# Field turns of a second group placed nearer to their first use, and index rows loaded in one transfer per stream: an attentional factorization machine on eight cores

## The chip, the cores and the metric

One Trainium2 chip, all eight cores. The batch is cut into eight equal shares; each core runs the same program on its own 512 samples, with its own copy of the tables and weights, and the cores exchange nothing. The metric is the device time of one execution in microseconds, that of the slowest core.

## The reference

A sample has 40 fields, each an index into a table `V` of 100,000 rows of 64 numbers and into a table `lin` of single numbers. For all pairs of fields the two rows are multiplied, sent through a small attention network, and averaged by its softmax:

```python
linear_part = jnp.sum(lin_table[x], axis=1)
embd = V_table[x]                                              # (2048, 40, 64)
pw = embd[:, :, None, :] * embd[:, None, :, :]                 # (2048, 40, 40, 64)
h = jax.nn.relu(jnp.einsum('bijk,ka->bija', pw, W1) + b1)
scores = jnp.einsum('bija,ao->bijo', h, W2) + b2
probs = jax.nn.softmax(scores, axis=2)
weighted_embd = jnp.sum(jnp.sum(probs * pw, axis=2), axis=1)
return jax.nn.sigmoid(linear_part + weighted_embd @ Wf + bf)[:, 0]
```

## The kernel before, in words

**Work and order.** A core's 512 samples are two groups of 256; a group is two halves of 128 samples. Since the pair (i, j) scores as (j, i), 820 pairs of fields are done per group. The pairs of both groups are cut into 205 units of 1024 columns, and every engine walks through the units in the same order. Group 0 is walked as two streams of 64 samples a half, units 0 to 51.25 and 51.25 to 102.5; group 1 follows as one stream from unit 102.5 on. The first pair that needs a new block of four fields of group 1 (line 245, `field_block`) stands at units 102.5, 103.75, 107, 112.25, 119.5, 128.75, 140, 153.25, 168.5 and 169.75, for blocks 0 to 9 (from `runs_of`, lines 56 to 62).

**POOL** (lines 358 to 414) gathers the table rows: 160 indirect DMAs of 128 rows (line 403), eight to a block of four fields, group 0 first. A gather waits for the one two before it to land (line 397); a memset of a scratch tile (line 401) or the copying of a finished row of scores into a square table (`square_run`, lines 360 to 368) stands between two gathers. For gathers 44 to 61 of group 1 it is the copies. The gathers read their row numbers from `idx`, which starts with the index loads: SP's lines 340 to 343 and ACT's line 610. For group 0, `idx` holds each stream's rows twice, in the lower 64 partitions as they are, in the upper 64 shifted by one field.

**PE** (lines 416 to 506), in each unit u: first the turns planned for u, then `hidden(u)` (eight matmuls with W1, line 463), and after each odd unit the scores of two earlier units (eight matmuls, line 476). A turn transposes a tile through PSUM: a block of four gathered fields (`fields`, line 429; it waits for the block's gathers to land, line 427), a block of scores (`block`, line 433), or tiles for the dot products of the fields (`part`, line 450, and `gram`, line 438). PE works in program order, so a turn that waits holds up all units behind it.

**ACT** (lines 508 to 626) empties what was turned (field blocks to `et`, line 515), and does the relu of each unit (line 622). **DVE** (lines 628 to 757) makes the products of the pairs, up to six units ahead of PE (line 643, `RING`), from `et`: for group 0 one factor lies in PSUM, for group 1 both lie in SBUF. A product waits for its field block to be emptied (line 640); ahead of a block's first product stands a small reduction that waits for that block's gathers (line 632). Softmax steps for group 0 begin at unit 160.

**Plan.** All turns are placed by unit, by hand: `FIELDS_AT` (line 47) gives the unit of each field turn, `PARTS_AT` and `GRAM_AT` (lines 50, 51) those of the Gram tiles; score blocks follow from `BLOCKS` (lines 199 to 204): those in question stand at units 99, 131 and 163. The turns are sorted by unit (line 207); field and Gram turns take two PSUM banks alternately (lines 213 to 216), and a part takes both (line 227). Semaphore values are counted from that order (line 233), so they follow the table. Parts of group 0 stand at units 150 to 155, its Gram turns at 156 to 165, parts of group 1 at 166 to 171; ACT scales the tile for a part one unit earlier, from `et`, for which all field blocks of that group must be emptied (line 570).

Of the kernel before, what the change touches and what calls it, by code (L numbers as in the profile page):

```python
# [12 lines left out]
P = 128  # L13
BANK = 512
HALVES = 2
# [9 lines left out]
CELL = 64  # L25
# [18 lines left out]
GRAM_ROWS = 12  # L44


FIELDS_AT = ((0, 2, 8, 18, 32, 46, 50, 55, 63, 78), (90, 98, 100, 106, 111, 120, 130, 140, 151, 158))


PARTS_AT = (tuple(range(150, 156)), tuple(range(166, 172)))  # L50
# [18 lines left out]

def attentional_fm(nc, x_idx, lin_first, lin_last, W1, b1, W2, b2, Wf, bf, sorting, out):  # L70
    G, _, FH = x_idx.shape
    F = FH // HALVES
    K = W1.shape[0]
# [41 lines left out]
    with ExitStack() as ctx:  # L115
        def sb(name, shape, dt=F32):
            return ctx.enter_context(nc.sbuf_tensor(name, shape, dt))

        def sem(name):
            return ctx.enter_context(nc.semaphore(name))  # L120
# [11 lines left out]
        idx = sb("idx", [P, len(STREAMS), FH], I32)  # L132
# [33 lines left out]
        idx_loaded = [sem(f"idx_loaded{i}") for i in range(len(STREAMS))]  # L166
# [32 lines left out]
        def turn_of_batch(n):  # L199
            return min(BASE[n + 1] + 3 + BASE[n + 1] % 2, NU)  # L200


        EVENTS = [(FIELDS_AT[g][i], ("fields", g, i)) for g in range(G) for i in range(NET)]
        EVENTS += [(turn_of_batch(n), ("block", n)) for n in range(NB)]
# [28 lines left out]
        def done(*use):  # L233
            return ORDER.index(use) + 1
# [20 lines left out]
        def block_of(u):  # L255
            return max(n for n in range(NB) if BASE[n] <= u)
# [9 lines left out]
        def seq_at(q):  # L266

            return LEAD + q + (GAP if q >= PAIRS else 0)

        def landing_of(number):  # L270

            if number < FREE * FPC * HALVES:
                i, r = divmod(number, FPC * HALVES)
                return landed_free[i], 16 * (r + 1)
            i, r = divmod(number - FREE * FPC * HALVES, FLIGHT)
            return landed[r], 16 * (i + 1)
# [28 lines left out]
        for number, part in enumerate(PARTS):  # L305
# [3 lines left out]
            (NU, n, what) for n in (5, 6, 7) for what in ("max", "below", "sum", "dots", "dot sum")  # L309
            if n > 5 or what not in ("max", "below")]  # L310
        ORDER_SOFT = [(number, what) for _, number, what in STEPS]
        ORDER_EXP = sorted(range(len(PARTS)), key=lambda n: (PARTS[n].exp, n))
        assert len(set(ORDER_SOFT)) == len(ORDER_SOFT) == 5 * len(PARTS)
# [12 lines left out]
        def last_unit(run):  # L326

            g, f, a, n, q = run
            return (q + n - 1) // UNIT if g else (STARTS[1] + q + n - 1) // CELLS
# [6 lines left out]
        @block.sync  # L336
        def _(sp):


            sp.dma_start(idx[0:CELL, 0, :], x_idx[0, 0:CELL, :]).then_inc(idx_loaded[0], 16)  # L340
            sp.dma_start(idx[0:CELL, 1, :], x_idx[0, CELL:P, :]).then_inc(idx_loaded[1], 16)
            sp.dma_start(idx[CELL:P, 1, 0:FH - HALVES], x_idx[0, CELL:P, HALVES:FH]).then_inc(idx_loaded[1], 16)
            sp.dma_start(idx[:, 2, :], x_idx[1]).then_inc(idx_loaded[2], 16)
            sp.dma_start(ident[:], sorting).then_inc(id_loaded, 16)
            for h in range(HALVES):
                half = slice(K * h, K * (h + 1))
                sp.dma_start(w1[half, :], W1).then_inc(w_loaded, 16)
                sp.dma_start(b1_col[half, :], b1.rearrange("(a o) -> a o", o=1)).then_inc(w_loaded, 16)
                sp.dma_start(w2_col[half, :], W2).then_inc(w_loaded, 16)
                sp.dma_start(wf_col[half, :], Wf).then_inc(w_loaded, 16)  # L350
            sp.dma_start(b2_col[:], b2.rearrange("(a o) -> a o", o=1).to_broadcast([P, 1])).then_inc(w_loaded, 16)
            sp.dma_start(bf_col[:], bf.rearrange("(a o) -> a o", o=1).to_broadcast([P, 1])).then_inc(w_loaded, 16)

            sp.wait_ge(y_ready, 1)
            sp.dma_start(out.rearrange("(c p) -> c p", p=P), y_rows[:]).then_inc(stored, 16)
            sp.wait_ge(stored, 16)

        @block.gpsimd
        def _(pool):
            def square_run(run):  # L360
                g, f, a, n, q = run

                pool.wait_ge(emptied, done("block", block_of(last_unit(run))))
                at = seq_at(q)

                if n > 1:
                    nc.gpsimd.tensor_copy(square[:, g, :, a:f, f], seq[:, :, at:at + n - 1])  # L367
                nc.gpsimd.tensor_copy(square[:, g, :, f, a:f + 1], seq[:, :, at:at + n]).then_inc(squared, 1)  # L368

            def square_rectangle(n):  # L370

                first, end = max(RECT, BASE[n]), BASE[n + 1]
                pool.wait_ge(emptied, done("block", n))
                rows = slice(first - RECT, end - RECT)
                for h in range(HALVES):
                    pairs = seq[:, h, seq_at(UNIT * first):seq_at(UNIT * end)].rearrange("p (i j) -> p i j", j=UNIT)
                    nc.gpsimd.tensor_copy(square[:, 1, h, rows, EARLY:F], pairs)  # L377
                    ins = nc.gpsimd.tensor_copy(square[:, 1, h, EARLY:F, rows].rearrange("p j i -> p i j"), pairs)
                ins.then_inc(squared, 1)

            fill = 0
            for g in range(G):
                for r in range(FH):
                    number = FH * g + r
                    if r == 0:
                        pool.wait_ge(idx_loaded[2 * g], 16 if g else 32)
                    if g == 0 and r == FH // 2:
                        pool.wait_ge(idx_loaded[1], 32)

                    k, h = divmod(r, HALVES)  # L390
                    stream, column = (2, r) if g else (2 * k // F, 2 * HALVES * (k % (F // 2)) + h)
                    if g > 0 and r % (FPC * HALVES) == 0:

                        pool.wait_ge(turned, done("fields", g - 1, r // (FPC * HALVES)))
                        pool.wait_ge(lin_done, NET * (g - 1) + r // (FPC * HALVES) + 1)
                    if number >= FREE * FPC * HALVES + FLIGHT:
                        pool.wait_ge(*landing_of(number - FLIGHT))
                    if number >= FREE * FPC * HALVES and (g == 0 or r - 1 not in SQUARES_AT):
                        if fill:
                            pool.wait_ge(fills, fill)  # L400
                        nc.gpsimd.memset(filled[:], 0.0).then_inc(fills, 1)  # L401
                        fill += 1
                    nc.gpsimd.indirect_dma_start(  # L403
                        out=raw[:, r // HALVES, ROW * (r % HALVES):ROW * (r % HALVES + 1)], out_offset=None,
                        in_=(lin_first, lin_last)[r % HALVES],
                        in_offset=bass.IndirectOffsetOnAxis(ap=idx[:, stream, column:column + 1], axis=0)).then_inc(
                            landing_of(number)[0], 16)
                    if g > 0 and r in SQUARES_AT:
                        square_run(SQUARES[SQUARES_AT.index(r)])

            for run in SQUARES[len(SQUARES_AT):]:
                square_run(run)
            for n in range(NB - 4, NB - 1):
                square_rectangle(n)
# [94 lines left out]
        def _(act):  # L509
# [97 lines left out]
                    if PARTS[number].exp == u < NU:  # L607
                        exponential(number)

            act.dma_start(idx[CELL:P, 0, 0:FH - HALVES], x_idx[0, 0:CELL, HALVES:FH]).then_inc(idx_loaded[0], 16)  # L610

            act.wait_ge(warm_zero, 1)
            nc.scalar.activation(warm[:], warm[:], ACT.Exp)
# [174 lines left out]
```

## Time and profile before

| | us |
|---|---|
| median of three timed runs | 456.83 |
| lowest and highest of them | 444.68, 459.18 |
| the profiled execution | 446.88 |
| its span on the slowest core (core 0) | 445.2 |
| spans of cores 0 to 7 | 445.2, 441.2, 443.3, 438.4, 437.2, 437.9, 435.5, 438.3 |
| busy on core 0: PE, ACT, DVE, POOL | 372.3, 295.4, 292.3, 247.6 |

The profile records each instruction of each engine on each core; the span runs from a core's first to its last instruction, and the execution's own time holds that and what lies around it. A row of a timeline gives start, duration, engine, line, operation, tiles and count, and in brackets how long the engine had been idle and what ended that.

### The profile page before, as it was taken

Reading aid. Unit: us, or ns where it says so; the run is one execution under the profiler, and the core shown is the slowest. Engines: PE = TensorE matmul, PEld = TensorE weight load, DVE = VectorE, ACT = ScalarE, POOL = GpSimd, SP = SyncE. Lnnn points to the kernel's source line nnn. Section 1 sums busy time; section 2 is a strip of 40 time slices with the busy share of each in tenths; the row PEclk is TensorE's granted clock in tenths of the full one; section 3 lists DMA queues with packets and bytes.
Section 4 is the critical chain, followed back from the end, with each engine's and each line's share of the span. In section 5 each row is a group of like instructions: output and inputs, shape, how many; then the busy total and the mean of one; then the engine's idle time right before and its main releaser. Section 6 shows DMA issues by size and latency. Waiting matters only on the chain.

```text
span 445.2 us, 10803 instructions; the slowest of 8 cores (435.5 to 445.2 us)
## 1 busy us (share of the span) xinstructions
PE 372.3 (84%) x3685; PEld 118.4 (27%) x3685; DVE 292.3 (66%) x395; ACT 295.4 (66%) x367; POOL 247.6 (56%) x448
## 2 busy tenths in 40 slices
PE   0239789899999899999968998969998999999930
PEld 0111222222222122222212212245434553322210
DVE  0315849497798578777763875812648687559975
ACT  1025467777778677787654784756799978888641
POOL 4776767767777677767698998775005000030310
PEclk9999899999999899999996998988999899999995
DMA  2111011111111111111001001110000000000000
GB/s 31 24 19 23 16 19 24 19 19 22 20 21 19 25 18 21 21 18 17 14 16 19 14 13 19 18 23 5 1 2 1 3 4 2 1 1 0 1 1 0
DMA packets 6715, 6.23 MB, mean 14 GB/s; under 512 B 3972, under 2 KB 4104, under 8 KB 6664
## 3 DMA queue, kind: packets, MB, share of 16 engines
q0 software_dynamic: 5120, 5.34, 7.8%
q8 instruction: 31, 0.51, 0.5%
q1 hardware_dynamic: 1464, 0.21, 0.3%
q14 instruction: 20, 0.16, 0.1%
q10 hardware_dynamic: 80, 0.02, 0.0%
HBM read 5.55 MB, written 0.00 MB: 12 GB/s over the span
## 4 chain that ended last, share of the span: by engine, by line
POOL 31%; PE 26%; issue 21%; DMA 12%; DVE 5%; ACT 3%; POOLq 1%; DVEq 0%; ACTq 0%
POOL raw L403 21%; PE ps L463 11%; DMA raw<-lin_first,idx 7%; POOL filled L401 6%; PE ps L450 6%; PE ps L476 5%; DMA raw<-lin_last,idx 4%; POOL square L367 2%; PE ps L438 2%; POOL square L368 2%; DVE prod L652 1%; ACT gram L564 1%; ACT scaled L576 1%; DMA idx<-x_idx 1%; DVE square L678 1%
## 5 line engine op out<-in xcount | busy, mean ns | idle before, releaser
L622 ACT ACTIVATE hid<-ps,b_col 128x1024 f32<-128x1024 f32 x205 | 221.8, 1115 | 81.0 <-PE ps L463 69.2
L463 PE MATMUL ps<-prod,w 64*64 64x512 f32 x1640 | 218.9, 635 | 14.9 <-DVE prod L652 7.5
L652 DVE TENSOR_TENSOR prod<-et 128x1024 f32<-128x1024 f32 (+7 forms) x137 | 126.5, 960 | 62.5 <-PE ps L463 59.7
L652 DVE TENSOR_TENSOR prod<-et,ps 128x1024 f32<-128x1024 f32 (+14 forms) x177 | 123.8, 767 | 37.2 <-ACT et L515 21.1
L476 PE MATMUL ps<-hid,w_slot 128*32 128x512 f32 x820 | 111.4, 612 | 0.1
L403 POOL DMA_INDIRECT raw<-lin_first,idx x80 | 81.7, 1021 | 28.9 <-issue 22.3
L403 POOL DMA_INDIRECT raw<-lin_last,idx x80 | 80.0, 1000 | 24.7 <-issue 21.8
L463 PEld LDWEIGHTS ps<-prod,w 64*64 64x64 f32 x1640 | 53.6, 137 | 130.9 <-issue 127.2
L367 POOL COPY square<-seq 128x2 f32<-128x2 f32 (+34 forms) x77 | 26.4, 343 | 84.0 <-ACT seq L540 83.8
L401 POOL MEMSET filled<- 128x256 f32 x115 | 36.7, 319 | 20.6 <-DMA raw<-lin_first,idx 7.8
L429 PE MATMUL ps<-ident,raw 128*128 128x128 f32 x80 | 15.0, 318 | 32.8 <-DMA raw<-lin_last,idx 31.0
L476 PEld LDWEIGHTS ps<-hid,w_slot 128*32 128x32 f32 x820 | 16.5, 108 | 86.9 <-issue 86.8
L450 PE MATMUL ps<-scaled,et 64*40 64x40 f32 x1024 | 28.0, 280 | 7.8 <-ACT et L515 2.3
L515 ACT COPY et<-ps 128x512 f32<-128x512 f32 x20 | 11.7, 586 | 34.3 <-PE ps L429 19.3
L450 PEld LDWEIGHTS ps<-scaled,et 64*40 64x40 f32 x1024 | 26.2, 195 | 18.5 <-issue 18.4
L368 POOL COPY square<-seq 128x2 f32<-128x2 f32 (+19 forms) x80 | 26.2, 329 | 0.0
L429 PEld LDWEIGHTS ps<-ident,raw 128*128 128x128 f32 x80 | 9.8, 159 | 50.4 <-issue 50.4
L564 ACT COPY gram<-ps 104x480 f32<-104x480 f32 (+1 forms) x24 | 11.1, 515 | 11.8 <-PE ps L450 9.5
L681 DVE TENSOR_REDUCE den<-square 128x20 f32<-128x800 f32 (+3 forms) x8 | 7.9, 987 | 15.1 <-ACT square L589 15.1
L377 POOL COPY square<-seq 128x88 f32<-128x88 f32 (+2 forms) x6 | 5.2, 860 | 18.9 <-ACT seq L540 18.9
L576 ACT ACTIVATE scaled<-et,wf_col 128x480 f32<-128x480 f32 (+1 forms) x24 | 14.5, 658 | 0.0
L438 PEld LDWEIGHTS ps<-ident,gram 104*128 104x128 f32 x80 | 10.4, 201 | 14.9 <-issue 14.9
(45 smaller groups left out, 109.6 us busy)
## 6 DMA issues: line engine op xcount, KB each, us to landing
raw<-lin_first,idx POOLq DMA_INDIRECT x80
raw<-lin_last,idx POOLq DMA_INDIRECT x80
ident<-sorting SPq DMA_DIRECT2D x1, 64.0 KB, 2.1
idx<-x_idx SPq DMA_DIRECT2D x2, 20.0 KB, 3.0
idx<-x_idx SPq DMA_DIRECT2D x1, 40.0 KB, 2.9
w<-W SPq DMA_DIRECT2D x2, 16.0 KB
b_col<-b SPq DMA_DIRECT2D x2, 0.2 KB
w_col<-W SPq DMA_DIRECT2D x2, 0.2 KB
```

The costliest lines, as they stand in the source:

```text
L367: nc.gpsimd.tensor_copy(square[:, g, :, a:f, f], seq[:, :, at:at + n - 1])
L368: nc.gpsimd.tensor_copy(square[:, g, :, f, a:f + 1], seq[:, :, at:at + n]).then_inc(squared, 1)
L401: nc.gpsimd.memset(filled[:], 0.0).then_inc(fills, 1)
L403: nc.gpsimd.indirect_dma_start(out=raw[:, r // HALVES, ROW * (r % HALVES):ROW * (r % HALVES + 1)], out_offset=None, in_=(lin_first, lin_la ...
L429: mm = nc.tensor.transpose(ps[:, bank, P * j:P * (j + 1)], raw[:, FPC * i + j, 1:1 + HALVES * K], ident[:])
L438: mm = nc.tensor.transpose(ps[:, bank, P * j:P * j + GP], gram[0:GP, FPC * i + j:P * F:F], ident[0:GP, 0:GP])
L450: mm = nc.tensor.matmul(ps[at:at + F, TURN_BANKS[s], F * r:F * (r + 1)], samples_of(g, s)[half, :, b + r], scaled[half, n % 2, s, :, r], s ...
L463: mm = nc.tensor.matmul(ps[K * xy:K * (xy + 1), 2 * (u % 2) + h, :], w1[half, :], prod[half, u % RING, BANK * xy:BANK * (xy + 1)], start=T ...
L476: mm = nc.tensor.matmul(ps[32 * c:32 * c + 32, SCORE_BANKS[n % 2], :], w2_slot[:, 32 * t:32 * t + 32], hid[:, u % HRING, BANK * h:BANK * ( ...
L576: nc.scalar.activation(scaled[:, n % 2, s, :, 0:rows], samples_of(g, s)[:, :, b:b + rows], ACT.Identity, scale=wf_col[:, 0:1]).then_inc(sc ...
L622: nc.scalar.activation(hid[:, u % HRING, :], z, ACT.Relu, bias=b1_col[:, 0:1]).then_inc(hid_ready, 1)
L652: ins = nc.vector.tensor_tensor(ring[:, at:at + wide * n].rearrange("p (n c) -> p n c", c=wide), et[:, g, first + wide * a:first + wide * ...
```

## The change

The units of group 1's ten field turns change, from 90, 98, 100, 106, 111, 120, 130, 140, 151, 158 to 98, 101, 104, 109, 116, 125, 137, 149, 158, 163. The index rows of each of group 0's two streams come in one transfer on SP, whose source pattern names the 64 rows twice, the second time two numbers further, in place of two transfers each; one of the four was issued by ACT. The upper two columns of `idx`, which no gather of these streams reads, are no longer loaded in the lower half.

```diff
-FIELDS_AT = ((0, 2, 8, 18, 32, 46, 50, 55, 63, 78), (90, 98, 100, 106, 111, 120, 130, 140, 151, 158))
+FIELDS_AT = ((0, 2, 8, 18, 32, 46, 50, 55, 63, 78), (98, 101, 104, 109, 116, 125, 137, 149, 158, 163))
@@ block.sync
-            sp.dma_start(idx[0:CELL, 0, :], x_idx[0, 0:CELL, :]).then_inc(idx_loaded[0], 16)
-            sp.dma_start(idx[0:CELL, 1, :], x_idx[0, CELL:P, :]).then_inc(idx_loaded[1], 16)
-            sp.dma_start(idx[CELL:P, 1, 0:FH - HALVES], x_idx[0, CELL:P, HALVES:FH]).then_inc(idx_loaded[1], 16)
+            for stream in range(2):
+                twice = bass.AP(tensor=x_idx.tensor, offset=FH * CELL * stream, ap=[[HALVES, 2], [FH, CELL], [1, FH - HALVES]])
+                sp.dma_start(idx[:, stream, 0:FH - HALVES], twice).then_inc(idx_loaded[stream], 16)
             sp.dma_start(idx[:, 2, :], x_idx[1]).then_inc(idx_loaded[2], 16)
@@ block.gpsimd
                     if r == 0:
-                        pool.wait_ge(idx_loaded[2 * g], 16 if g else 32)
+                        pool.wait_ge(idx_loaded[2 * g], 16)
                     if g == 0 and r == FH // 2:
-                        pool.wait_ge(idx_loaded[1], 32)
+                        pool.wait_ge(idx_loaded[1], 16)
@@ block.scalar
-            act.dma_start(idx[CELL:P, 0, 0:FH - HALVES], x_idx[0, 0:CELL, HALVES:FH]).then_inc(idx_loaded[0], 16)
```

## Rows read from the trace of the kernel before

**Rows 1.** Spans of the two slowest cores: us, mean granted clock of TensorE.

```profile
core 0: 445.2 us, clock 0.955
core 1: 441.2 us, clock 0.961
```

**Rows 2.** Timeline of PE, core 0: start, us, what, count, idle before.

```profile
181.35 0.66 PE L429 MATMUL ps<-ident,raw 128*128 128x128 f32 x4
...
199.87 1.09 PE L463 MATMUL ps<-prod,w 64*64 64x512 f32 x8 [0.55 <-ACT hid L622]
...
235.34 1.08 PE L429 MATMUL ps<-ident,raw 128*128 128x128 f32 x4 [5.14 <-DMA raw<-lin_last,idx]
236.36 3.69 PE L463 MATMUL ps<-prod,w 64*64 64x512 f32 x16
...
259.49 1.09 PE L463 MATMUL ps<-prod,w 64*64 64x512 f32 x8 [0.97 <-ACT hid L622]
...
272.34 1.09 PE L429 MATMUL ps<-ident,raw 128*128 128x128 f32 x4 [2.15 <-DMA raw<-lin_last,idx]
...
283.10 1.95 PE L463 MATMUL ps<-prod,w 64*64 64x512 f32 x16
...
285.98 1.95 PE L463 MATMUL ps<-prod,w 64*64 64x512 f32 x16
```

**Rows 3.** Timeline of PE, core 1, units 90 to 153.

```profile
184.04 0.66 PE L429 MATMUL ps<-ident,raw 128*128 128x128 f32 x4
...
252.13 0.63 PE L429 MATMUL ps<-ident,raw 128*128 128x128 f32 x4 [3.80 <-DMA raw<-lin_last,idx]
...
281.46 1.95 PE L463 MATMUL ps<-prod,w 64*64 64x512 f32 x16
...
290.12 0.63 PE L429 MATMUL ps<-ident,raw 128*128 128x128 f32 x4 [0.58 <-ACT gram L564]
292.67 1.49 PE L450 MATMUL ps<-scaled,et 64*40 64x40 f32 x47 [1.92 <-ACT et L515]
...
304.04 2.48 PE L450 MATMUL ps<-scaled,et 64*40 64x40 f32 x95 [0.51 <-ACT gram L564]
```

**Rows 4.** Timeline of POOL, core 0, gathers of group 1.

```profile
232.62 0.97 POOL L403 DMA_INDIRECT raw<-lin_last,idx  x1 [0.16 <-issue]
...
237.60 0.97 POOL L403 DMA_INDIRECT raw<-lin_first,idx  x1 [0.36 <-issue]
...
256.68 2.03 POOL L403 DMA_INDIRECT raw<-lin_first,idx  x1
...
260.31 0.97 POOL L403 DMA_INDIRECT raw<-lin_last,idx  x1 [0.15 <-DMA raw<-lin_first,idx]
```

**Rows 5.** Timeline of POOL, core 3, first and seventh of a run of gathers.

```profile
228.83 0.97 POOL L403 DMA_INDIRECT raw<-lin_first,idx  x1 [0.15 <-issue]
...
246.82 0.97 POOL L403 DMA_INDIRECT raw<-lin_first,idx  x1 [0.15 <-issue]
```

**Rows 6.** Timeline of POOL, core 0, first gather.

```profile
5.46 1.10 POOL L403 DMA_INDIRECT raw<-lin_first,idx  x1 [4.76 <-DMA idx<-x_idx]
```

**Rows 7.** Timeline of POOL, core 1, first gather.

```profile
4.29 1.10 POOL L403 DMA_INDIRECT raw<-lin_first,idx  x1 [3.59 <-DMA idx<-x_idx]
```

**Rows 8.** Page, DMA: a queue's packets, MB, share; an issue's size, us to landing.

```profile
q1 hardware_dynamic: 1464, 0.21, 0.3%
...
idx<-x_idx SPq DMA_DIRECT2D x1, 40.0 KB, 2.9
```

**Rows 9.** Timeline of PE, core 0, behind the turns at units 18 and 50.

```profile
65.41 2.22 PE L463 MATMUL ps<-prod,w 64*64 64x512 f32 x16 [1.42 <-DVE prod L652]
...
116.18 0.65 PE L429 MATMUL ps<-ident,raw 128*128 128x128 f32 x4
116.77 1.95 PE L463 MATMUL ps<-prod,w 64*64 64x512 f32 x16
```

**Rows 10.** Timeline of PE, core 0, first part of group 1.

```profile
343.49 2.47 PE L450 MATMUL ps<-scaled,et 64*40 64x40 f32 x95 [1.70 <-ACT dot L555]
```

## The prediction

> **What bounds the kernel now.** Read the spans of the cores first [rows 1]: the program ends with its slowest core, so a change has to help core 0 (445.2 us), but also core 1 (441.2), which has less to gain, as will be seen. Then the timeline of PE in the stretch of the diff, units 90 to 165 [rows 2]. A pair of units takes 2.88 us there (283.10 to 285.98), 1.44 a unit, and PE has no idle time except at field turns: it stands 5.14 us ahead of the turn at unit 120 and 2.15 ahead of that at unit 140, each time until a gather has landed. Core 1 shows the same 3.80 ahead of unit 130 [rows 3]. After the long wait PE is also slow: the first two units take 3.69 us where a pair takes 1.95, at a lower granted clock [rows 2], 1.7 us more in that pair alone.
>
> Next, POOL, which issues the gathers. With DVE at rest, three gathers take 4.98 us, 1.66 each (232.62 to 237.60, [rows 4]). With DVE multiplying two SBUF operands all the time, six take 17.99 us on core 3, 3.00 each [rows 5]; on core 0 one takes 3.63, its issue 2.03 instead of 0.97 [rows 4]. So the gathers are no fixed clock: they hurry while PE stalls (DVE then stands too) and drag while PE runs. That feedback decides the size of the gain.
>
> **Later turns, the PE side.** Nothing is added or dropped: ten turns, ten evictions, in another place. On PE, a turn costs 0.59 us (116.18 to 116.77, [rows 9]). What moves is the unit at which PE first has to have a gather. I walk core 0 from its turn at unit 90 (181.35, [rows 2]) to unit 149, where block 7 now turns, with no stall: 59 units of 1.44 are 85.0; seven turns and two score-block turns of 0.59 are 5.3; the two waits for the relu behind score blocks are 0.55 and 0.97 [rows 2]; less 0.5, since 149 is odd and the scores come after it: 91.3, so unit 149 is reached at 272.7. The same walk from core 1's 184.04 [rows 3] gives 275.3. To unit 125 it is 54 us (35 units, five turns, one block, 0.55): 235.3 on core 0; to unit 137 about 254.8.
>
> **Later turns, the gather side.** Block 5's last gather was issued at 232.62 [rows 4] and released PE at 235.34 [rows 2], so 2.7 us after issue. Now the last two of its gathers come while DVE still multiplies, 3.0 instead of 1.66 each for about one of them more: 236.9, a wait of 1.6 at unit 125. For the next two blocks of eight gathers PE takes 19.4 and 17.9 us, 18.7 on average. DVE can't use all of it: with the field turned three units ahead of its first pair, and six buffers of products, it runs out of work some three units of PE's (4.3 us) ahead of the turn and gets the field after it; I estimate 5 us of rest a block. In a cycle of 18.7 + s, POOL then issues 13.7/3.0 + (5 + s)/1.66 gathers; that is eight at s = 0.7. So some 0.6 us of stall a block stays where gathers bind: 1.6 + 0.6 + 0.6 = 2.8 on core 0. Unit 149 is turned at 275.5 and multiplied from 276.1; before, unit 149 started at 285.98 + 0.94 (second of its pair), 286.9. Gain on core 0: 10.8 us. Core 1 has two to three microseconds in hand at each of these turns, and I charge it nothing: 275.9 against 281.46 + 0.94 = 282.4, a gain of 6.5.
>
> **Blocks 8 and 9.** Block 8 turned at unit 151, between two Gram parts that use both turn banks: 0.58 us wait for the bank, 0.63 of turn, 1.92 for the eviction [rows 3]. At 158 it stands among Gram turns, which take one bank each. The part behind it keeps only the usual 0.51 wait (304.04, [rows 3]): 2.6 us go. Given back: stretch 156 to 166 holds two field evictions on ACT instead of one, and ACT ends last there, since PE waits 1.70 us for it at the end of the stretch [rows 10]: 0.6. Net 2.0 on each core. All else, the end included, moves up unchanged.
>
> **DVE and ACT at the other turns.** Field blocks are now ready three units ahead instead of six to thirteen. In group 0 the turn at unit 50 stands 3.5 units ahead and the units behind it follow with no idle time [rows 9]: I take nothing. With a turn less than one unit ahead (unit 18) the wait was 1.42 [rows 9]; eight turns at that price are 11.4 us, and less than nothing isn't to be had.
>
> **Index transfers.** Two half loads on two queues (SP and ACT) become one load of 128 rows on SP; stream 1 saves one issue too, and what follows on SP (group 1's indices, the identity, the weights) moves up; it is needed past 16 us, so this is hidden. ACT's queue loses one issue, far ahead of its first eviction. What counts is the first gather: 5.46 on core 0, 4.29 on core 1 [rows 6, 7]. As bounds: group 1's load, 128 rows in one transfer, lands 2.9 us after issue [rows 8], so at about 4.0 here, ahead of what core 0 waited for: 0.9 earlier at best. At worst the rows go one after the other: 1,464 packets took 0.3% of sixteen engines' 445 us [rows 8], 14.6 ns each; 128 of them are 1.9 us later. All gathers and PE behind them shift by this, one for one. I take +0.5, the middle, for every core.
>
> The Trainium skill speaks against this part ("DMA: Bandwidth & Descriptors", section "Why a DMA increments its semaphore by 16 and not by 1"): a transfer runs on the largest number of engines, up to 16, that divides the outermost size of both access patterns. The new source pattern starts with a 2. By it two engines would carry 64 rows each, 0.9 us from the row above in place of 0.5, and the sum below would be 0.4 more; no row here shows which engine a packet took.
>
> **Sum.** Core 0: 445.2 - 10.8 - 2.0 + 0.5 = 432.9. Core 1: 441.2 - 6.5 - 2.0 + 0.5 = 433.2. Core 2 (443.3 before) waits for gathers as core 0 does and gains as much. Core 1 is the slowest; the profiled execution took 446.88 us, 1.7 more than its span, so 434.9. The three timed runs have their median at 456.83, from 444.68 to 459.18; the profiled one lies at their low end, and the sum is against it alone.
>
> **Rivals.** (a) *The gathers drag all the way.* If DVE's rests are too short to help, sixteen gathers at 3.00 [rows 5] are 48 us: block 7 lands at 283.3, unit 149 starts at 283.9, and core 0 gains 3.0 + 2.0 - 0.5: 440.7, with the launch 442.4. For it: PE no longer stops, and what fed the gathers was its stops. Against: DVE must wait in every block, as it did not before. This also is how the edit could fail to do what it says: stalls moved, not removed.
> (b) *Slower: POOL waits a whole product at every step.* Issue and two copies of each gather all pay as in the worst row; 3.63 us a gather [rows 4], 58 for sixteen: block 7 lands at 293.4, unit 149 starts at 294.0, 7.1 later than before; less 2.0, plus 0.5: 450.8 and 452.5 in all. It decides from 3.3 us a gather on. Against it: core 3 averaged 3.00 with DVE running, and a stalled PE stops DVE and so heals this.
> The Trainium skill has this as a rule ("SBUF — State Buffer", section "Who interferes with whom"): a DVE instruction with two SBUF inputs and a GpSimd instruction that reads SBUF exclude each other for the whole instruction. The trace agrees with an issue that takes 2.03 us beside group 1's products and 0.97 with DVE at rest [rows 4]; how often one meets the other is what (b) and the forecast differ in.
> (c) *DVE is late after each turn*, 1.42 us eight times: most of the gain goes, 445.0 to 446.3 in all, no change. Against it the turn at unit 50.
>
> **How the numbers follow.** Forecast (430 to 440) 0.58; (a) 0.22; (c) 0.09; (b) 0.06; a larger gain, if no stall stays and the clock never drops, 0.05 (under 430). About 2% is what a measurement of this kernel can tell from no change, 437.9 here. Faster by more: 0.58 + 0.05, less the forecast's part above 437.9, 0.61; within 2%: 0.33; slower: 0.06. The range takes in (a) and most of (c): 428 to 446. The likeliest one's own is 430 to 440.
>
> **What would show it.** In the changed profile: PE's waits for gathers in units 98 to 149 under 4 us on core 0, where two alone took 7.3; no slow pair behind them; unit 149 near 276; no wait for an eviction between the Gram parts of units 150 and 151; no wait for DVE at the units three behind a turn; first gather at 4.5 to 6; DVE at rest about 5 us in each block. Wrong would be: gathers of group 1 at 3 us throughout, with PE's wait at unit 149 over 8 us; a first gather past 7 us; or PE waiting for products behind the turns.

## The result and the profile after

The changed kernel took 440.68 us (median of 20 runs, 437.36 to 456.35) against 443.61 us before (20 runs beside them, 440.06 to 459.18); the ratio is 0.9923, 95% interval 0.9899 to 0.9947. It is faster by 0.8%, inside the 2% that the forecast counts as no change; the forecast, 434.9 us, lay 2.7% under the execution that it was worked out from. Ratios here and below, and the spans in the table of experiments, leave out disturbed runs, in which some cores end later than they otherwise do. The profiled executions differ by more than the medians: 446.88 before, 437.36 after, the lowest of its twenty.

The spans of the eight cores after the change come first.

```profile
core 0: 430.8 us, clock 0.981
core 1: 435.7 us, clock 0.965
core 2: 430.2 us, clock 0.981
core 3: 434.3 us, clock 0.963
core 4: 429.1 us, clock 0.967
core 5: 427.4 us, clock 0.967
core 6: 430.3 us, clock 0.966
core 7: 427.7 us, clock 0.980
```

Core 0, which set the end before [rows 1], lost 14.4 us; core 1 lost 5.5 and sets the end now. The upper four cores end at 428.4 (median), the lower four at 432.6.

The page's chain of work that ended last, by engine, after the change:

```profile
PE 70%; issue 12%; DVE 9%; ACT 7%; DVEq 0%; ACTq 0%
```

No POOL and no DMA is left in it; before, they were 31% and 12%. What remains is PE, and "issue", time in which an engine waits for nothing that the profile shows.

Next, the timeline of PE on core 0, from unit 90 to the first parts, as [rows 2] of before.

```profile
177.85 1.95 PE L463 MATMUL ps<-prod,w 64*64 64x512 f32 x16
...
189.34 0.66 PE L429 MATMUL ps<-ident,raw 128*128 128x128 f32 x4
...
232.25 0.66 PE L429 MATMUL ps<-ident,raw 128*128 128x128 f32 x4
...
252.20 0.66 PE L429 MATMUL ps<-ident,raw 128*128 128x128 f32 x4
...
272.51 0.63 PE L429 MATMUL ps<-ident,raw 128*128 128x128 f32 x4 [2.26 <-DMA raw<-lin_last,idx]
273.07 1.09 PE L463 MATMUL ps<-prod,w 64*64 64x512 f32 x8
```

The turns at units 98, 125 and 137 wait for nothing; the waits of 5.14 and 2.15 us are gone, and so is the slow pair behind the first (1.09 for a unit behind the wait of 2.26). One wait for a gather is left, 2.26 us at unit 149; nothing waits for DVE. Unit 149 is multiplied at 273.1.

The timeline of PE on core 1, which sets the end, from unit 90 to the parts of group 0, as [rows 3]:

```profile
184.49 1.95 PE L463 MATMUL ps<-prod,w 64*64 64x512 f32 x16
...
276.80 0.66 PE L429 MATMUL ps<-ident,raw 128*128 128x128 f32 x4
...
280.00 2.74 PE L450 MATMUL ps<-scaled,et 64*40 64x40 f32 x95 [0.53 <-ACT et L515]
...
289.46 2.45 PE L450 MATMUL ps<-scaled,et 64*40 64x40 f32 x92 [0.55 <-ACT gram L564]
292.20 0.38 PE L450 MATMUL ps<-scaled,et 64*40 64x40 f32 x4 [0.29 <-issue]
...
293.94 1.45 PE L450 MATMUL ps<-scaled,et 64*40 64x40 f32 x46 [0.41 <-ACT gram L564]
295.79 0.37 PE L450 MATMUL ps<-scaled,et 64*40 64x40 f32 x5 [0.41 <-issue]
296.56 1.26 PE L450 MATMUL ps<-scaled,et 64*40 64x40 f32 x43 [0.40 <-issue]
```

No gather holds PE up any more, and the eviction wait of 1.92 us between the parts [rows 3] is gone. But parts (96 short matmuls each, the last one 32) are cut by stops in the middle: the part at 293.94 runs 46 matmuls, stops for 0.41 us, runs 5, stops for 0.40, runs the rest.

Such stops are not new, and the forecast's own rows had one in view: the part of 292.67 in [rows 3] shows 47 matmuls, since it goes on behind two stops. Core 1 before:

```profile
294.55 0.40 PE L450 MATMUL ps<-scaled,et 64*40 64x40 f32 x6 [0.39 <-issue]
295.31 1.23 PE L450 MATMUL ps<-scaled,et 64*40 64x40 f32 x42 [0.35 <-issue]
```

Before, that core issued its last gather at 296.8 us, with 7 gathers beside the parts, and the four parts behind that one have no stop. With the change PE comes to the parts earlier, 11 gathers fall beside them, the last one at 302.8, and stops stand in the third, fourth and fifth part. In both kernels cores 4 to 7 show no such stop.

The view of one line's instructions shows it for all six parts at once; core 1 after the change first (idle time counts the rows of matmuls and those of weight loads):

```profile
L450 PE MATMUL ps<-scaled,et x512: 227/278/308, 280.0 to 306.7; 64*40 64x40 f32 x171
its engine sat idle before it (us, times) until:
  issue: 11.6, 15
  ACT gram L564: 1.4, 3
  ACT et L515: 0.5, 1
```

And core 7, the same six parts:

```profile
L450 PE MATMUL ps<-scaled,et x512: 256/278/302, 277.9 to 298.9; 64*40 64x40 f32 x171
its engine sat idle before it (us, times) until:
  issue: 6.8, 6
  ACT gram L564: 1.6, 3
```

One matmul lasts as long on both (median 278 ns). Six idle times for "issue" belong to the order of the work, on core 1 there are nine more (its four stops, on both kinds of rows, and one ahead of a part), and its parts take 26.7 us from first to last, core 7's 21.0. After the part with two stops PE is slow as well, as the windows of core 1 show (from, to, length, PE busy and its instructions, granted clock, DMA share, GB/s):

```profile
290.00:295.00 5.00, 4.29 (x134) 1.00 0.08 18
295.00:300.00 5.00, 4.20 (x70) 0.66 0.13 23
300.00:304.00 4.00, 3.76 (x98) 1.00 0.10 21
```

The W1 matmuls of one unit that fall into it take 2.43 us (seven rows from 297.68 on) where eight take 1.09. By units, counted from the first W1 matmul of unit 150 to that of unit 156, in the profiled executions:

| us | core 0 | 1 | 2 | 3 | 4 | 5 | 6 | 7 |
|---|---|---|---|---|---|---|---|---|
| before | 25.9 | 28.0 | 27.1 | 24.7 | 24.6 | 24.8 | 24.7 | 24.9 |
| after | 27.2 | 26.9 | 24.9 | 25.5 | 21.4 | 21.4 | 21.4 | 21.4 |

This is the place that the forecast missed: here the cores of one die gained 3.2 to 3.5 us, those of the other 2.2 at best, and two of them lost about one. The mean of cores 0 to 3 went from 26.4 to 26.1.

Last, the first gather on core 0 and core 1 [rows 6, 7]:

```profile
4.83 1.10 POOL L403 DMA_INDIRECT raw<-lin_first,idx  x1 [4.13 <-DMA idx<-x_idx]
```

```profile
4.84 1.10 POOL L403 DMA_INDIRECT raw<-lin_first,idx  x1 [4.14 <-DMA idx<-x_idx]
```

On all eight cores it is issued at 4.83 to 5.28 us.

### The profile page after: what moved, and what is told of

The parts are those of the page before. It is cut to its first block, busy times and chain, and to the rows that moved or that the text cites. A ratio compares the mean times of both kernels' runs of the same rounds, so it can differ in the third digit from the quotient of the medians.

```text
span 435.7 us, 10801 instructions; the slowest of 8 cores (427.4 to 435.7 us)
## 1 busy us (share of the span) xinstructions
PE 369.4 (85%) x3685; PEld 116.7 (27%) x3685; DVE 290.9 (67%) x395; ACT 296.4 (68%) x367; POOL 251.7 (58%) x448
## 4 chain that ended last, share of the span: by engine, by line
PE 70%; issue 12%; DVE 9%; ACT 7%; DVEq 0%; ACTq 0%
PE ps L463 40%; PE ps L476 19%; PE ps L450 6%; DVE prod L651 5%; PE ps L438 3%; ACT hid L621 3%; PE ps L429 2%; ACT gram L564 1%; ACT seq L547 1%; ACT scaled L576 1%; DVE square L682 1%; ACT square L589 1%; ACT et L515 1%; DVE square L677 1%; DVE num L685 1%
## 5 line engine op out<-in xcount | busy, mean ns | idle before, releaser
L463 PE MATMUL ps<-prod,w 64*64 64x512 f32 x1640 | 216.5, 620 | 19.2 <-DVE prod L651 12.0
L651 DVE TENSOR_TENSOR prod<-et 128x1024 f32<-128x1024 f32 (+7 forms) x137 | 124.3, 957 | 50.3 <-PE ps L463 28.1
L403 POOL DMA_INDIRECT raw<-lin_first,idx x80 | 83.4, 1042 | 28.0 <-issue 20.6
L403 POOL DMA_INDIRECT raw<-lin_last,idx x80 | 84.0, 1050 | 24.7 <-issue 22.4
L463 PEld LDWEIGHTS ps<-prod,w 64*64 64x64 f32 x1640 | 51.7, 133 | 136.5 <-issue 133.1
L367 POOL COPY square<-seq 128x2 f32<-128x2 f32 (+34 forms) x77 | 25.1, 326 | 73.3 <-ACT seq L540 73.1
L450 PE MATMUL ps<-scaled,et 64*40 64x40 f32 x1024 | 28.9, 277 | 7.7 <-ACT gram L564 3.5
L429 PE MATMUL ps<-ident,raw 128*128 128x128 f32 x80 | 14.0, 301 | 21.7 <-DMA raw<-lin_last,idx 21.7
L368 POOL COPY square<-seq 128x2 f32<-128x2 f32 (+19 forms) x80 | 25.5, 320 | 0.0
```

The costliest lines, as they stand in the source:

```text
L403: nc.gpsimd.indirect_dma_start(out=raw[:, r // HALVES, ROW * (r % HALVES):ROW * (r % HALVES + 1)], out_offset=None, in_=(lin_first, lin_la ...
L429: mm = nc.tensor.transpose(ps[:, bank, P * j:P * (j + 1)], raw[:, FPC * i + j, 1:1 + HALVES * K], ident[:])
L450: mm = nc.tensor.matmul(ps[at:at + F, TURN_BANKS[s], F * r:F * (r + 1)], samples_of(g, s)[half, :, b + r], scaled[half, n % 2, s, :, r], s ...
L463: mm = nc.tensor.matmul(ps[K * xy:K * (xy + 1), 2 * (u % 2) + h, :], w1[half, :], prod[half, u % RING, BANK * xy:BANK * (xy + 1)], start=T ...
L651: ins = nc.vector.tensor_tensor(ring[:, at:at + wide * n].rearrange("p (n c) -> p n c", c=wide), et[:, g, first + wide * a:first + wide * ...
```

## The experiments

The table gathers all comparisons of at least six executions; 4, 6 and 8, of two or one, stand in the text. In each, the cores of one die end later than the other's: cores 4 to 7 on chips A and B, cores 0 to 3 on C, D and E. So they stand as "later die" and "earlier die", the mean span of its four cores, median over the runs; "slowest" is the median of the slowest core's span. Numbers in brackets are those used in the expectations.

| kernel | ratio, interval | later die | earlier die | slowest |
|---|---|---|---|---|
| *chip A, before* | | 441.7 | 437.9 | 443.8 |
| (1) turns alone | 0.9893, 0.9823 to 0.9962 | 436.2 | 428.7 | 439.0 |
| (2) index alone | 1.0020, 0.9986 to 1.0053 | 442.3 | 438.4 | 444.3 |
| (3) blocks 0 to 7 alone | 0.9989, 0.9959 to 1.0020 | 441.3 | 436.0 | 443.9 |
| *chip B, before* | | 442.5 | 438.0 | 445.0 |
| (5) parts on every second unit | 0.9876, 0.9844 to 0.9908 | 437.4 | 432.3 | 440.2 |
| (7) blocks 8 and 9 alone | 0.9907, 0.9874 to 0.9940 | 439.1 | 435.0 | 440.6 |
| *chip C, before* | | 442.0 | 438.3 | 443.7 |
| (9) before, made 3.4 us late | 1.0038, 1.0006 to 1.0071 | 443.7 | 439.4 | 446.1 |
| (10) turns alone, made 3.4 us late | 0.9865, 0.9825 to 0.9906 | 435.9 | 432.3 | 438.5 |
| (11) the change | 0.9870, 0.9831 to 0.9910 | 435.8 | 430.0 | 439.6 |
| *chip D, before* | | 442.2 | 438.2 | 444.0 |
| (12) parts ten units later | 0.9936, 0.9913 to 0.9959 | 438.3 | 437.3 | 440.7 |
| *chip E, before* | | 442.4 | 438.4 | 443.9 |
| (13) as 12, softmax later too | 0.9743, 0.9712 to 0.9774 | 430.5 | 426.0 | 432.5 |
| (14) the change | 0.9904, 0.9871 to 0.9938 | 436.1 | 429.6 | 439.4 |

**(1) and (2): the two halves of the diff.** The table of turns alone, and the index transfers alone (the diff's other lines).

> The kernel before with the new units of the field turns alone, index loads as before. Theory A (the slowest core, 1, comes late to the turns for other reasons, has only some 5 us of stalls to lose, and the index load costs it 0.5 us): ratio to before 0.989 to 0.993, half a microsecond better than the whole change; core 1 or 3 slowest, first gather at 4.2 to 4.3 on most cores. Rival B (the index load is what helps, the turns give back what they save): ratio 0.997 to 1.003. Rival C (the index load costs much more than 0.5): 0.985 or less.

> The kernel before with the new index loads alone, field turns at their old units. Theory A: first gather between 4.8 and 5.3 us on every core, ratio 1.000 to 1.002, too small to measure. Rival B: 0.992 to 0.996. Rival C: 1.005 or more.

The turns carry all of the gain; (1) rests on three of its six executions, and its interval is wide. Index alone can't be told from no change.

**(3) Blocks 0 to 7 moved, 8 and 9 left at 151 and 158.**

```diff
-... (90, 98, 100, 106, 111, 120, 130, 140, 151, 158))
+... (98, 101, 104, 109, 116, 125, 137, 149, 151, 158))
```

> The kernel before with the new units for blocks 0 to 7 alone; blocks 8 and 9 stay at 151 and 158, index loads as before. Theory A, with the gain of block 8's move (3.3 us on cores 4 to 7) given back on the slow cores as gaps of issue among the Gram parts: the program is within 0.003 of the turns alone, while on cores 4 to 7 units 150 to 156 take 24.7 us again instead of 21.4. Rival D (the move of blocks 8 and 9 carries part of the gain on the slow cores too): 0.004 to 0.007 slower than the turns alone.

No gain. The timeline of PE on core 4, one of the later die, shows at the turn of block 8 where it went:

```profile
293.14 1.09 PE L429 MATMUL ps<-ident,raw 128*128 128x128 f32 x4 [8.51 <-DMA raw<-lin_last,idx]
```

PE came earlier to unit 151 and waited there for the eight gathers of block 8, 4.0 to 8.6 us on the eight cores. Theory A missed, and rival D has the direction: it is 0.0096 slower than the turns alone, more than the 0.004 to 0.007 that D had. What the first eight turns win is lost again unless block 8 moves too.

**(7) The counterpart: only blocks 8 and 9 moved.**

```diff
+... (90, 98, 100, 106, 111, 120, 130, 140, 158, 163))
```

> The kernel before with blocks 8 and 9 alone moved, to units 158 and 163; blocks 0 to 7 and the index loads as before. Theory A': the waits for gathers at units 111 to 140 stay, as in the kernel before; the parts lose the eviction between them, 3.3 us on the fast die and less than 1 on the slow one, which sets the end: ratio 0.996 to 1.000. Together with blocks 0 to 7 alone (0.999) that does not add up to the turns' 0.989, since each half waits where the other one would have moved. If it is blocks 8 and 9 that carry the whole gain (rival D): 0.987 to 0.992.

0.9907, against 0.9893 for all ten turns on another chip: these two turns alone bring some 3 us on each die, and 4.4 on the slowest core. Theory A' missed, rival D's range held.

**(4) and (6): the changed kernel without the gathers beside the parts.** In 4 the last sixteen gathers are left out; in 6 four memsets stand in place of each, so that POOL stays busy (15.0 of 20 us from 280 on, on core 1; 13.7 in the changed kernel). Both then compute the last two blocks of group 1 from rows of group 0, so the result is not the reference's.

```diff
...
+                    if g > 0 and r >= 8 * FPC * HALVES:
+                        continue
```

> The changed kernel without the last 16 gathers of group 1 (blocks 8 and 9 are turned from the rows that group 0 left in the buffer, so fields 32 to 39 of group 1 are wrong). Nothing is gathered while the Gram parts of units 150 to 155 run. Theory E (PE's gaps of issue in that stretch on cores 0 to 3 come from gathers beside it): units 150 to 156 take 21.4 to 22 us on all cores instead of 25 to 27 on cores 0 to 3, and these cores end 4 us earlier. Rival F (the gaps belong to the cores and their instruction stream): 25 to 27 us again on cores 0 to 3, ends unchanged.

> The changed kernel with the last 16 gathers replaced by four memsets each on POOL (fields 32 to 39 of group 1 are wrong): POOL is as busy as before, but nothing is gathered beside the Gram parts. If the gathers' transfers make PE's gaps of issue (theory E): units 150 to 156 take 21.4 us on all cores, as without the gathers. If POOL's own activity does it: 24 to 28 us on the slow die again.

4 measured 0.9724 (0.9654 to 0.9794), two executions, spans 426.8 to 431.1 in the profile; 6 took 431.69 us in one execution, spans 427.3 to 430.0. Units 150 to 156 took 21.3 to 21.5 us on all eight cores of both. The line of the parts in 4, on core 1, has no stops beyond the six:

```profile
L453 PE MATMUL ps<-scaled,et x512: 250/278/312, 280.0 to 300.9; 64*40 64x40 f32 x171
its engine sat idle before it (us, times) until:
  issue: 7.5, 6
  ACT gram L567: 1.6, 3
```

So the stops come with the gathers, not with POOL being busy with memsets, and so does most of the distance between the dies: against the turns alone on the same chip, 4 ends 6.6 us earlier on the later die (436.2 to 429.6) and 0.3 on the earlier (428.7 to 428.4).

**(5) Thinner: the parts of group 0 on units 150, 152 to 160**, Gram turns, group 1's parts and blocks 8 and 9 shifted to suit.

> The turns alone, with the six Gram parts of group 0 at every second unit (150 to 160) instead of 150 to 155; their Gram turns follow at 161 to 170, parts of group 1 at 171 to 176, their turns at 177 to 186, field blocks 8 and 9 at 162 and 165. The same instructions in another order. Theory E (on the slow die PE's instructions for a part arrive too late while gathers run; half as dense, they arrive in time): the gaps of issue among the parts go on that die, which ends 3 to 6 us earlier, the other die unchanged within 1; ratio to before 0.975 to 0.985. Rival F (the gaps belong to each part, however dense): no better than the turns alone, 0.987 to 0.993. Rival G (ACT, or a gather, is late in the new order): worse than the turns alone.

No better than the turns alone (rival F): from unit 150 to 190 the later die's cores took 107.3 to 112.5 us against 104.4 to 109.5 on the earlier, and every core of the later die still has stops in its parts, no core of the earlier. Gathers and parts still ran together, only for longer.

**(8) No gathers of group 1 at all**, with the changed kernel's turns and index.

> The changed kernel without any gather of group 1 (its fields are those of group 0): what PE needs when no gather is late or runs beside it after some 134 us. Theory E: the two dies end within 2 us of each other, units 78 to 90 and 150 to 156 take 17.2 and 21.4 us on every core, and the slowest core ends near 424 to 427. If the slow die is slow for a reason of its own: its cores stay 4 to 8 us behind and still show gaps of issue.

One execution, 453.99 us; the result is not the reference's. Cores 0 to 5 ended at 422.2 to 425.2, the last two later:

```profile
core 6: 437.2 us, clock 0.968
core 7: 452.3 us, clock 0.966
```

The expectation missed: cores 6 and 7 took 94.7 and 107.6 us from unit 2 to 50, where the others took 81.4 to 83.9, while group 0's gathers ran (core 7's units 18 to 32 took 32.1 us, core 0's 21.0). Why is not known; it was one execution. From unit 90 on all eight took the same time stage for stage. In this run all differences between cores arise while gathers run.

**(9) and (10): do waits for gathers swallow a late PE?** Unit 60's eight W1 matmuls run five times, so PE is 3.4 us late from there on, in the kernel before and in that with the turns alone.

```diff
-                for h in range(HALVES):
+                for h in [h for _ in range(5 if u == 60 else 1) for h in range(HALVES)]:
```

> The kernel before, with the eight matmuls of unit 60 done five times, which makes PE of every core about 3.8 us later from there on (the result is the same). Theory S (PE's waits for gathers at units 111 to 140 swallow lateness from earlier units, so that cores of unequal lateness leave them nearly together): the ends of the cores move by much less than 3.8, 0 to 1 us on the fast die and 1 to 2.5 on the slow one; ratio to before 1.002 to 1.006. Rival H (lateness runs through to the end): all cores 3.5 to 4 us later, ratio 1.008 or more.

> The turns alone, with the same 3.8 us of extra matmuls at unit 60. Theory S: with the turns nearer to their first use the waits are short, so the slow die's cores end 3 to 3.8 us later than with the turns alone, the fast die's 1 to 2.5 (its waits of some 2 us at units 125 and 149 still swallow a part); ratio to before 0.995 to 0.999 where the turns alone have 0.989. Rival H': the lateness is swallowed here as well, 0.989 to 0.992.

> The changed kernel once more, beside the other kernels and on the same chip. Theory A with the index load at 0.5 us: ratio to before 0.989 to 0.993, the fast die's cores some 9 us earlier at their ends, the slow die's 5 to 6.5, the slowest core of a run only 4 to 5. If the slowest core gained as much as the mean core, the ratio would be 0.983 or less.

Before, the 3.4 us cost 1.7 on the later die, 1.1 on the earlier and 2.4 on the slowest core: a PE that comes late waits less for the gathers. With the turns moved, the earlier die pays more of it (432.3 against 430.0 in 11, whose new index loads differ too), but the later die nothing (435.9 against 435.8): theory S had 3 to 3.8 there and missed. A reading that fits, and that was not taken further, is that the gathers still set the end there, no longer by a wait but by the parts they run beside (units 150 to 156 took 26.5 to 29.3 us on that die). 11 is the change once more, with the ends of the dies where they were expected.

**(12) and (13): the parts behind the gathers.** If the overlap costs, parts that start later are cheaper. 12 puts group 0's parts at 160 to 165 and everything of that kind ten units later; 13 also moves group 0's softmax. The index transfers are those of before in both.

```diff
-... (90, 98, 100, 106, 111, 120, 130, 140, 151, 158))
+... (98, 101, 104, 109, 116, 125, 137, 149, 159, 166))
-PARTS_AT = (tuple(range(150, 156)), tuple(range(166, 172)))
-GRAM_AT = (tuple(range(156, 166)), tuple(range(172, 182)))
+PARTS_AT = (tuple(range(160, 166)), tuple(range(176, 182)))
+GRAM_AT = (tuple(range(166, 176)), tuple(range(182, 192)))
...
-        PARTS = [Part(0, ((0, 10),), 3, 160, 161, 164, 172),
+        PARTS = [Part(0, ((0, 10),), 3, 160, 161, 164, 182),   (12)
+        PARTS = [Part(0, ((0, 10),), 3, 166, 167, 170, 182),   (13)
```

> The turns of the diff, but group 0's Gram parts stand at units 160 to 165 in place of 150 to 155, its Gram turns and group 1's behind them ten units later too, blocks 8 and 9 at 159 and 166, so that most of the parts of group 0 run after the last gathers (which ended near 303 us in the changed kernel). The half-density arrangement (5) helped nothing. Theory E (PE stands only where Gram parts and gathers run at the same time): on the cores of the slower die the parts of group 0, now units 160 to 166, take 22 to 24 us in place of 25 to 28 at units 150 to 156, the slowest core ends 2 to 3 us earlier than with the diff, ratio 0.980 to 0.986. Rival L (the die is late for another reason, or the Gram turns and softmax that now come ten units later lengthen the end by as much): parts at 25 us and more, or a longer stretch from unit 172 on; ratio 0.988 to 1.000.

12 missed by its own making. DVE's row on core 4, and what PE waits for behind it:

```profile
308.26 0.99 DVE L676 TENSOR_REDUCE mx<-square 128x20 f32<-128x800 f32 x1 [20.12 <-POOL square L368]
```

```profile
310.53 1.99 PE L463 MATMUL ps<-prod,w 64*64 64x512 f32 x8 [8.48 <-DVE prod L652]
```

Softmax steps stand at fixed units too. With the parts gone from ahead of it, unit 160 came before POOL had copied its squares, which stand behind its last gather; DVE works in order and kept the products back. All eight cores of the profile then ended within 3.1 us of each other: a wait that all share hides who was late.

> As (12), with the softmax steps of group 0 on DVE and ACT moved behind the parts as well: first at unit 166 in place of 160, the others alike. In (12) DVE stood 20 us at its maximum of unit 160 until POOL had copied the squares behind the last gather, and PE 7 to 8.5 us behind it; here that wait goes. Theory E (PE's gaps go with gathers beside the parts, and the slower die's lateness with them): units 160 to 166 at 21 to 23 us on all cores, ratio 0.978 to 0.986, the slowest core 2 to 4 us earlier than with the diff on the same chip. Rival L (the late die is late for another reason, or the softmax of group 0 now stands in the way of what comes at units 182 and on): ratio as with the diff, 0.986 to 0.995, with a longer stretch behind unit 172.

> The changed kernel once more, beside (13) on the same chip: 0.987 to 0.993 as in its two comparisons so far, the parts of group 0 at 21 to 22 us on one die and 25 to 28 on the other.

13 is the fastest kernel of the study with the right result: 434.53 us (6 runs) against 441.22 for the change and 446.22 before on that chip; ratio 0.9743 to before, faster than theory E's range, and 0.984 to the change. The dies in the profile:

```profile
die 0 (median of its cores): 432.3 us, clock 0.967
die 1 (median of its cores): 426.4 us, clock 0.964
```

PE on core 1, from the second part on; the last gather of this core was issued at 308.43 us:

```profile
302.58 2.44 PE L450 MATMUL ps<-scaled,et 64*40 64x40 f32 x91 [1.20 <-ACT gram L564]
305.37 0.40 PE L450 MATMUL ps<-scaled,et 64*40 64x40 f32 x5 [0.35 <-issue]
...
308.76 2.67 PE L450 MATMUL ps<-scaled,et 64*40 64x40 f32 x95
...
317.18 2.50 PE L450 MATMUL ps<-scaled,et 64*40 64x40 f32 x96
```

While gathers are still issued, a stop; behind them every part in one piece. Units 160 to 166 took 23.3, 24.7, 22.5 and 24.3 us on cores 0 to 3 and 21.8 to 21.9 on cores 4 to 7; from unit 162 on all eight agree within 0.1 us (units 162 to 164: 8.2 or 8.3). Theory E holds for the parts: those of group 0 lost time on the later die because gathers ran beside them. It does not account for the whole gain. The two kernels plan the same turns up to unit 149, and differ in their index transfers and in the order behind. From unit 137 to the end, the four cores of the later die took 174.0 us on the mean in 13 and 176.7 in 14, those of the earlier 171.4 and 172.1: 0.7 of the 2.7 us are common to both dies, and some 2.0 are left for the stops that went.

## Why the prediction missed, point by point

**The waits for gathers: right in sum, not in place.** The forecast left 2.8 us of stall on core 0 at units 125 to 149; the trace has 2.26, all at unit 149. From unit 90 to the turn at 149, without that wait, core 0 took 92.4 us (177.85 to 270.25) and core 1 92.3, where 91.3 was worked out. That core 0 multiplied unit 149 at 273.1 and not at 276.1 comes from its start, not from the turns: unit 90 stood at 177.85 there, against 181.35. (The 1.6 us at unit 125 should have been 1.4 by the forecast's own terms: 235.34 and 1.34 more are 236.7, not 236.9.) No wait for DVE followed a turn, so rival (c) falls.

**The gathers' pace: the picture right, the prices not.** In this timeline of POOL on core 0 the first three gathers come while DVE rests, the others while DVE multiplies:

```profile
249.16 0.97 POOL L403 DMA_INDIRECT raw<-lin_last,idx  x1 [0.15 <-issue]
250.71 0.97 POOL L403 DMA_INDIRECT raw<-lin_first,idx  x1 [0.16 <-issue]
252.41 0.97 POOL L403 DMA_INDIRECT raw<-lin_last,idx  x1 [0.32 <-issue]
...
260.37 1.78 POOL L403 DMA_INDIRECT raw<-lin_first,idx  x1
263.98 1.78 POOL L403 DMA_INDIRECT raw<-lin_last,idx  x1 [0.15 <-issue]
```

At rest they come every 1.5 to 1.7 us (1.66 in the forecast), beside the products here every 3.6, which was rival (b)'s price and not the forecast's 3.00. DVE's rests kept the sum the same: DVE waited 3.06 and 2.20 us at block 6's turn, 5.3 in all, where 5 was estimated. The Trainium skill ("SBUF — State Buffer", section "Who interferes with whom") has a DVE instruction with two SBUF inputs and a GpSimd instruction that reads SBUF exclude each other; the trace agrees in that an issue takes 1.78 us beside the products and 0.97 at rest.

**The index: right on core 1 alone, and too small to matter.** Core 1's first gather moved from 4.29 to 4.84, 0.55 later for the 0.5 charged on every core; core 0's came 0.6 earlier. By the Trainium skill ("DMA: Bandwidth & Descriptors", section "Why a DMA increments its semaphore by 16 and not by 1") two engines carry the new transfer, which by the forecast's estimate costs 0.4 more; the spread of the eight cores, 4.83 to 5.28, does not tell the two apart.

**Blocks 8 and 9: the step that failed.** "The part behind it keeps only the usual 0.51 wait: 2.6 us go. … Net 2.0 on each core." The eviction wait went as told, and the earlier die gained 3.2 to 3.5 us in units 150 to 156 and gave back 0.5 in units 160 to 166 (17.2 to 17.7 on all eight cores). (The 2.6 counts the turn's own 0.63 as gone, which only moved; the 0.5 is where it went.) But units 150 to 156 of the later die went from 24.7 to 28.0 us to 24.9 to 27.2: the parts there are broken by gathers that run beside them, and PE, which now came earlier, ran more parts beside gathers. The sum priced that at nothing, though [rows 3] shows a broken part; so the term of 2.0 on each core, with its premise that the part keeps only its usual wait, is what failed. From the start of unit 149 to the end, cores 0 and 1 gained 0.5 us in place of 2.0, the later die 0.9 on the mean, the earlier 2.5. Runs 4 and 6 show that the gathers are the cause. What the stops cost: units 150 to 156 take 4.7 us more on the mean of the later die than on the earlier, and leaving the gathers out is worth 6.6 us to the later die and 0.3 to the earlier (4 against 1, with only two executions of 4). 13 ended 5.6 us earlier on the later die and 6.9 on the slowest core than the change on the same chip, but also 3.6 on the earlier, which has no such stops; in the profiles most of that arises ahead of unit 137, and why is open.

**The two parts don't add as told.** The forecast gave 10.8 or 6.5 us to the first eight turns and 2.0 to the last two. Alone, the first eight gave nothing on the slowest core (3) and the last two 4.4 us (7), nearly the 4.8 of all ten (1). On the means of the dies the two together bring more than each by itself: 0.4 and 3.4 us on the later die where all ten bring 5.5, and 1.9 and 3.0 on the earlier where they bring 9.2. A gain ahead of the next wait is lent until that wait moves too.

**The sum against one execution.** The profiled one (446.88) lay 3.3 us above the median that twenty runs then gave (443.61). So 3.3 of the 12.0 us that the forecast took off were luck of that run. The 437.36 us of the profiled execution after the change lie in the forecast's 430 to 440 by luck of the same kind, 3.3 below the median of its twenty. Between the two profiles, core 1 ended at 435.7 us for the 433.2 worked out: it lost 1.0 up to unit 149 (277.4 for 276.4, the 0.5 for the index counted) and 1.5 behind it. On chip E, the later die gained 6.3 us (442.4 to 436.1), where the sum for core 1 had 8.0; and the slowest core gained only 4.5, since inside that die it now stands 3.3 us above the mean, where it stood 1.5 before. In 13 it stands 2.0 above; that would fit the broken parts as its cause, but was not shown. "Core 1 is the slowest" held, for a reason not in the sum.

**The rivals.** None of (a), (b) and (c) is what happened: the waits did go, POOL left the chain, and the gathers still delay the end, through PE's stops on one die. That the median, 440.68, lies close to the 442.4 of (a) is chance.

## What to carry to other kernels

When a wait is taken away in a kernel whose cores all have to end, ask what the wait was hiding: the next wait of the same kind (3), and the lateness of cores that had been made equal by it (9, 12). Move a whole chain of due times together: turns, parts and softmax steps all stand at fixed units here, and each one that stayed behind gave back the gain or a part of it (3, 12) until all had moved (13). And sum over the slowest of the eight cores as several runs show it, not over the one that a single profile happened to catch.

## What the runs showed of the hardware

Beside indirect gathers, PE stops in the middle of a part, with all its inputs there by the profile: 0.2 to 0.4 us at a time, on core 1 after 92, 46, 51 and 89 matmuls of about 26 ns each (96 in 2.49 us). The third part, with one stop, took 4.48 us from its start to that of the next on core 1 and 3.90 on core 7; the fourth, with two stops and a spell at the lower clock behind them (0.66 granted in the mean of 295 to 300 us, 1.00 before and after), 7.10 and 4.29; all six cost 5.7. In the profiles of both kernels and of all runs with these gathers, idle times of this kind inside a part stand on the later die alone, and none more than 1.5 us behind the issue of a core's last gather; without the gathers there are none (4, 6, 8). Units without parts show no such loss: units 102 to 116 took 22.0 us on all eight cores of the changed kernel, gathers and all.

The Trainium skill ("SBUF — State Buffer", section "Who interferes with whom") says that a DMA never contends with a compute engine; taken for PE's time, this case differs by the 5.7 us, and at what PE and the gathers meet no run shows. That short matmuls use up PE's instructions fastest, and that these come late while gathers run, would fit, but was only argued. The trace's packets of 16 KB in an instruction queue do not speak for it: beside the parts they took 0.9 to 1.3 us each on core 1 and 0.9 to 1.1 on core 7. Why it is one die, and why cores 6 and 7 fell back in run 8, stays open too.
